# Expert outputs of a state-space and mixture-of-experts layer: scattered per tile to token order, in place of stored in sorted order and gathered

**Profile.** How to read it: one execution, slowest core, us unless ns; L and a number is a source line. 1 busy time by engine, 2 the same in 40 slices (tenths; PEclk the granted TensorE clock), 3 DMA queues, 4 the chain that set the end, 5 groups by cost and what they waited for, 6 DMA issues and landing times. The chain is left out here.

```text
span 475.4 us, 11853 instructions
## 1 busy us (share of the span) xinstructions
PE 420.9 (89%) x3387; PEld 370.2 (78%) x3387; DVE 394.6 (83%) x666; ACT 317.3 (67%) x898; POOL 236.0 (50%) x272
## 2 busy tenths in 40 slices
PE   1047999999999899999899999899998999799991
PEld 1035788887999899999899999899996555478881
DVE  6989666775659999999999999999972359994997
ACT  2686799998776677777566557565556566426873
POOL 4595777777414222222262354544222777766730
PEclk9999899999899999999999999999999999989997
DMA  9997334623221122212322135332212819188544
GB/s 237 259 413 262 102 116 113 182 75 85 80 55 36 30 45 44 43 34 44 71 57 44 34 91 136 87 73 46 44 39 42 224 52 229 51 228 215 162 128 132
DMA packets 111415, 52.77 MB, mean 111 GB/s; under 512 B 48880, under 2 KB 106392, under 8 KB 111384
## 3 DMA queue, kind: packets, MB, share of 16 engines
q1 hardware_dynamic: 106328, 43.48, 35.0%
q0 software_dynamic: 4096, 8.40, 5.9%
q10 hardware_dynamic: 960, 0.52, 0.4%
HBM read 28.12 MB, written 24.25 MB: 110 GB/s over the span
## 5 line engine op out<-in xcount | busy, mean ns | idle before, releaser
L1444 PE MATMUL PS<-AR 128*128 128x128 f32 x1184 | 140.1, 277 | 3.3 <-ACT AR L766 3.3
L1444 PEld LDWEIGHTS PS<-AR 128*128 128x128 f32 x1184 | 136.8, 194 | 3.9 <-ACT AR L766 3.8
L766 ACT ACTIVATE AR<-PS,VC 128x256 f32<-128x256 f32 x296 | 112.1, 490 | 4.3 <-PE PS L1432 3.1
L1430 PE MATMUL PS<-XT,RR 128*128 128x256 f32 x296 | 86.0, 291 | 3.8 <-POOL XT L579 3.5
L1431 PE MATMUL PS<-XT,RR 128*128 128x256 f32 x296 | 82.6, 279 | 0.0
L1432 PE MATMUL PS<-XT,RR 128*128 128x256 f32 x296 | 82.5, 279 | 0.0
L579 POOL TENSOR_TENSOR XT<-XTF,XT 128x256 fp32r<-128x256 f32 x35 | 31.3, 895 | 96.1 <-ACT XT L743 96.1
L573 POOL DMA_INDIRECT sorted_tokens<-RA,posi x64 | 63.3, 989 | 23.1 <-issue 10.6
L603 POOL TENSOR_TENSOR AR<-AR,b2p 128x256 f32 x37 | 32.9, 890 | 55.8 <-ACT AR L779 52.9
L1430 PEld LDWEIGHTS PS<-XT,RR 128*128 128x128 f32 x296 | 55.7, 188 | 5.5 <-POOL XT L579 5.2
L779 ACT ACTIVATE AR<-PS 128x128 f32 x74 | 16.6, 275 | 63.8 <-PE PS L1444 59.5
(11 more groups left out here) (230 smaller groups left out, 856.3 us busy)
## 6 DMA issues: line engine op xcount, KB each, us to landing
sorted_tokens<-AR SPq DMA_DIRECT2D x10, 512.0 KB, 5.9
XSIN<-sorted_tokens SPq DMA_DIRECT2D x160, 32.0 KB
sorted_outputs<-AR SPq DMA_DIRECT2D x37, 128.0 KB, 1.9
RA<-in_L_attn_x_dram SPq DMA_DIRECT2D x8, 512.0 KB, 8.2
normalised_tokens<-RA SPq DMA_DIRECT2D x16, 256.0 KB, 2.6
RB<-normalised_tokens SPq DMA_DIRECT2D x8, 512.0 KB, 7.1
AR<-in_L_ffn_W_dram SPq DMA_DIRECT2D x15, 256.0 KB, 3.2
out_dram<-RB SPq DMA_DIRECT2D x7, 512.0 KB, 3.3
```

The source lines that it names most:

```text
L766: nc.scalar.activation(HID[n][:, k, :], ps[2 * n + k // 2][:, (k % 2) * FT:(k % 2 + 1) * FT], ACT.Relu, bias=B1C[:, e, k:k + 1]).then_inc( ...
L1430: T.matmul(bank, W1h[slot][:, w], XT[:, 0:FT], start=True, stop=False)
L1444: ins = T.matmul(ps[5 + h][:, 0:D], HID[n][:, k, h * P:(h + 1) * P], W2S[slot][:, k, :], start=(n == 0 and k == 0), stop=(n == 1 and k == ...
```

**Starting point.**

| what | value |
| --- | --- |
| median of 3 runs (lowest, highest) | 476.3 us (475.16, 478.68) |
| the profiled execution | 477.18 us, span 475.4 us |
| TensorE, VectorE, ScalarE, GpSimd busy, whole span | 420.9, 394.6, 317.3, 236.0 us |
| 0 to 55 us (load, normalise, sort): TensorE, VectorE, GpSimd busy | 23.5, 45.0, 35.3 us |
| 55 to 150 us (chunks, first tiles) | 92.9, 65.5, 59.3 us |
| 150 to 364 us (tiles) | 207.6, 198.6, 76.1 us |
| 364 to 410 us (recurrence) | 43.9, 31.4, 32.9 us |
| 410 to 475 us (projection, normalisation, output) | 53.0, 54.1, 32.5 us |

**Task.**

```python
xn = _layernorm(x)
# branch 1: projections, gate with a 3-tap convolution, diagonal recurrence, output projection
u = xn @ W_x.T + b_x; g = sigmoid(xn @ W_g.T + b_g)
u = u * g + (conv(u) + conv_b) * (1 - g)
dt = clip(mean(softplus(xn @ W_dt.T + b_dt)), 0.001, 2.0)
A = -softplus(A_raw); A_d = exp(A * dt); B_d = (A_d - 1) / (A + 1e-6) * B_ssm
new = A_d * carry + B_d * u_t; y_t = sum_s(new * C_ssm)      # scan over 256 steps
attn = layernorm(xn + y @ W_out.T + b_out) * ln_g + ln_b
# branch 2: expert pair (h, h+1) by the token's first two features
h = mod(int(xn[:, 0] + xn[:, 1]), 8)
ffn = sum over e in (h, (h + 1) % 8) of 0.5 * (relu(xn @ W1[e] + b1[e]) @ W2[e] + b2[e])
out = x + attn + ffn
```

**Change tried.** The sorted table's rows grow from 128 to 144 floats; the 129th word of each scattered row is the token's number, which an iota puts beside the tokens in SBUF. Padding rows hold numbers past the end of the token-order table. Each tile loads its 256 numbers as well. GpSimd no longer adds the bias in place for a plain store: it makes the low part of tile i + 2 first, then copies tile i's numbers, adds the bias from one buffer to another, scatters both halves of the tile to the token-order table, and waits until they have landed. The two output buffers become one in and one out. The 64 gathers go; eight plain loads of 512 KB read the table in the last stage, and four additions of x come earlier there (pieces 3, 4, 5, 6 of the recurrence, before 5, 9, 12, 14). The clearing of the padded output rows goes. The chunk loops of ScalarE and VectorE are written out.

```diff
-        xs_dram = nc.dram_tensor("sorted_tokens", [ROWS, D], F32).ap()
-        ys_dram = nc.dram_tensor("sorted_outputs", [ROWS, D], F32).ap()
+        xs_dram = nc.dram_tensor("sorted_tokens", [ROWS, DX], F32).ap()
+        yt_dram = nc.dram_tensor("expert_outputs", [NTOK + NDUMP, D], F32).ap()
...
-        YSB = AR[:, 8 * CH:9 * CH]
+        YIN = AR[:, 8 * CH:8 * CH + FT].rearrange("p (h d) -> p h d", h=FH)
+        YOUT = AR[:, 8 * CH + FT:9 * CH].rearrange("p (h d) -> p h d", h=FH)
...
# SyncE
+                ids = xs_i[t] if isinstance(t, int) else xs_i[bass.ds(t, 1)].rearrange("o p h d -> p (o h) d")
+                sp.dma_start(id_slot(t).rearrange("p (h o) -> p h o", o=1), ids, allow_slow_non_contiguous=True).then_inc(s_ids, 16)
...
                     load_tile(i + 3)
-                    sp.wait_ge(s_yad, i + 1)
+                    sp.wait_ge(s_idc, i + 1)
                     sp.sem_inc(s_step2, 1)
-                    sp.wait_ge(s_yst, i * 16 + 32)
-                    sp.sem_inc(s_step2, 1)
-                    sp.dma_start(ys_v[bass.ds(i, 1)].rearrange("o p h d -> p (o h) d"), tile_of(YSB, i)).then_inc(s_yst, 16)
...
             for n in range(NAR):
                 load_x(n)
+            sp.wait_ge(s_osc, bounds[E] * (16 * FH))
+            sp.sem_inc(s_step2, 1)
+            for n in range(NB8):
+                load_base(n)
...
# GpSimd
-                    nc.gpsimd.indirect_dma_start(out=xs_dram, in_=XN[:, t, :], in_offset=None,
+                    nc.gpsimd.indirect_dma_start(out=xs_dram, in_=RA[:, t * DI:t * DI + DX], in_offset=None,
...
                 if g >= 1:
-                    pool.wait_ge(s_yad, bounds[g])
+                    pool.wait_ge(s_yad, bounds[g] + 1)
...
                 with pool.Fori(bounds[g], bounds[g + 1]) as i:
-                    pool.wait_ge(s_ysb, i + 2)
-                    nc.gpsimd.tensor_tensor(tile_of(YSB, i), tile_of(YSB, i), b2p[:, :].rearrange("p (o d) -> p o d", o=1).broadcast_to([P, FH, D]),
-                                            ALU.add).then_inc(s_yad, 1)
                     with pool.If(i >= NLOW - 2):
                         with pool.If(i < bounds[E] - 1):
                             low_part(i + 2)
+                    pool.wait_ge(s_ids, i * 16 + 16)
+                    nc.gpsimd.tensor_copy(idx[:, :], id_slot(i)).then_inc(s_idc, 1)
+                    pool.wait_ge(s_ysb, i + 2)
+                    nc.gpsimd.tensor_tensor(YOUT, YIN, b2p[:, :].rearrange("p (o d) -> p o d", o=1).broadcast_to([P, FH, D]),
+                                            ALU.add).then_inc(s_yad, 1)
+                    pool.wait_ge(s_idc, i + 1)
+                    pool.sem_inc(s_step, 1)
+                    pool.wait_ge(s_yad, i + 2)
+                    pool.sem_inc(s_step, 1)
+                    for h in range(FH):
+                        nc.gpsimd.indirect_dma_start(out=yt_dram, in_=YOUT[:, h, :], in_offset=None,
+                                                     out_offset=bass.IndirectOffsetOnAxis(ap=idx[:, h:h + 1], axis=0)
+                                                     ).then_inc(s_osc, 16)
+                    pool.wait_ge(s_osc, i * (16 * FH) + 16 * FH)
+                    pool.sem_inc(s_step, 1)
...
-            for n in range(NB8):
-                for t in range(TB8):
-                    k = n * TB8 + t
...
-                    nc.gpsimd.indirect_dma_start(out=GA[n][:, t, :], out_offset=None, in_=ys_dram,
...
# ScalarE
-            with act.Fori(1, NCH // 2 - 1) as i:
+            for i in range(1, NCH // 2 - 1):
...
                     act.wait_ge(s_m2, i + 1)
-                    act.wait_ge(s_yst, i * 16 + 16)
+                    act.wait_ge(s_yad, i + 1)
                     for h in range(FH):
-                        ins = nc.scalar.activation(YSB[:, bass.ds((i & 1) * FT + h * D, D)], ps[5 + h][:, 0:D], ACT.Copy, scale=0.5)
+                        ins = nc.scalar.activation(YIN[:, h, :], ps[5 + h][:, 0:D], ACT.Copy, scale=0.5)
...
# VectorE
-            with dve.Fori(1, NCH // 2 - 1) as i:
+            for i in range(1, NCH // 2 - 1):
...
             def add_x(n):
-                dve.wait_ge(s_gat[n], 16 * TB8)
+                dve.wait_ge(s_gat[n], 16)
...
-            XQ = (DPB - 3, DPB + 1, DPB + 4, DPB + 6)
+            XQ = (DPB - 5, DPB - 4, DPB - 3, DPB - 2)
```

More of the change, by code:

```diff
@@ L44, in ssm_moe_layer @@
     ROWS = (MAXT + 3) * FT
+    DX = 144
+    DI = D + 1
+    ZR = 2 * 512 // DX
+    NDUMP = ZR * P
+    assert ROWS % NDUMP == 0
+    NZ = ROWS // NDUMP
     PIECES = [0, NT // 8, NT // 2, NT]
@@ L62, in sem @@
             return ctx.enter_context(nc.semaphore(name))
-        xs_dram = nc.dram_tensor("sorted_tokens", [ROWS, D], F32).ap()
-        ys_dram = nc.dram_tensor("sorted_outputs", [ROWS, D], F32).ap()
+        xs_dram = nc.dram_tensor("sorted_tokens", [ROWS, DX], F32).ap()
+        yt_dram = nc.dram_tensor("expert_outputs", [NTOK + NDUMP, D], F32).ap()
         xn_dram = nc.dram_tensor("normalised_tokens", [NTOK, D], F32).ap()
-        RA = sb("RA", [P, NTOK])
+        RA = sb("RA", [P, (NT - 1) * DI + DX])
         RB = sb("RB", [P, HB, NTOK])
         RC = sb("RC", [P, HB, NTOK])
-        XN = RA[:, :].rearrange("p (t d) -> p t d", d=D)
-        UT = [RA[:, :].rearrange("p (g c) -> p g c", g=NG), RC[:, 0, :].rearrange("p (g c) -> p g c", g=NG)]
-        YT = [RC[:, 1, :], RA[:, :]]
+        XNI = RA[:, 0:NT * DI].rearrange("p (t d) -> p t d", d=DI)
+        XN = XNI[:, :, 0:D]
+        TOKEN = RA[:, 0:NT * DI].bitcast(I32).rearrange("p (t d) -> p t d", d=DI)[:, :, D]
+        UT = [RA[:, 0:NTOK].rearrange("p (g c) -> p g c", g=NG), RC[:, 0, :].rearrange("p (g c) -> p g c", g=NG)]
+        YT = [RC[:, 1, :], RA[:, 0:NTOK]]
         INTRA = RB[:, 0, 0:NTOK // 2].rearrange("p (g m) -> p g m", m=2 * Q)
@@ L117, in ssm_moe_layer @@
         XSIN = sb("XSIN", [P, 2 * FT])
-        YSB = AR[:, 8 * CH:9 * CH]
+        YIN = AR[:, 8 * CH:8 * CH + FT].rearrange("p (h d) -> p h d", h=FH)
+        YOUT = AR[:, 8 * CH + FT:9 * CH].rearrange("p (h d) -> p h d", h=FH)
         TG = AR[:, 9 * CH:11 * CH]
         identity = sb("identity", [P, P])
-        vrows = sb("vrows", [8 + E * KB, P])
+        bor = sb("bor", [P, D])
+        vrows = bor[0:8 + E * KB, :]
         VC = sb("VC", [P, 8 + E * KB])
@@ L135, in ssm_moe_layer @@
         bo = sb("bo", [P, D])
-        bor = sb("bor", [P, D])
         bop = sb("bop", [P, D], BF16)
@@ L156, in ssm_moe_layer @@
         tsi = sb("tsi", [P, E], I32)
+        NID = 4
+        idr = sb("idr", [P, NID * FH], I32)
+        idx = sb("idx", [P, FH], I32)
         consts = sb("consts", [P, 4])
@@ L276, in ssm_moe_layer @@
         s_fill = sem("sorted_tokens_cleared")
-        s_fily = sem("sorted_outputs_cleared")
         s_wo = sem("out_weights_ready")
@@ L321, in ssm_moe_layer @@
         s_yad = sem("expert_bias_added")
-        s_yst = sem("expert_output_stored")
+        s_tok = sem("token_numbers_ready")
+        s_ids = sem("token_numbers_of_tile_loaded")
+        s_idc = sem("token_numbers_of_tile_in_place")
+        s_osc = sem("expert_output_scattered")
         s_inj = sem("injection_ready")
@@ L328, in ssm_moe_layer @@
         s_ytr = sem("y_piece_transposed")
-        s_gat = [sem(f"expert_outputs_gathered_{n}") for n in range(NB8)]
+        s_gat = [sem(f"expert_outputs_loaded_{n}") for n in range(NB8)]
         s_xr = [sem(f"x_reloaded_{n}") for n in range(NB8)]
@@ L341, in ssm_moe_layer @@
         xn_v = xn_dram.rearrange("(t p) d -> p t d", p=P)
[L342 to L349, removed]
+        xs_v = xs_dram[:, 0:D].rearrange("(t k b) (q a) -> q t b k a", k=FT // Q, b=Q, q=NQ)
+        xs_i = xs_dram.bitcast(I32).rearrange("(t h p) d -> t p h d", h=FH, p=P)[:, :, :, D:D + 1]
+        yt_v = yt_dram[0:NTOK, :].rearrange("(t p) d -> p t d", p=P)
+        xs_z = xs_dram.rearrange("(a p r) d -> a p (r d)", p=P, r=ZR)
         small = [(vrows[0:2, :], b_x.rearrange("(b p) -> b p", p=P)), (vrows[2:4, :], b_g.rearrange("(b p) -> b p", p=P)),
@@ L364, in slot, with id_slot @@
             return bass.ds((i & 1) * FT, FT)
-        def tile_of(region, i):
-            return region[:, slot(i)].rearrange("p (h d) -> p h d", h=FH)
+        def id_slot(i):
+            return idr[:, bass.ds((i & (NID - 1)) * FH, FH)]
         def gate_cols(n):
@@ L382, in _ @@
         def _(sp):
-            sp.sem_inc(s_yst, 32)
             for q in range(8):
@@ L390, in _ @@
             for n in range(NZ):
[L391 to L397, removed]
+                sp.dma_start(xs_z[n], ZERO[:, 0:ZR * DX]).then_inc(s_fill, 16)
             for k in range(2):
@@ L436, in _ @@
             sp.wait_ge(s_fill, 16 * NZ)
-            sp.wait_ge(s_fily, 16 * NY)
             for s in range(2):
@@ L441, in _ @@
             sp.wait_ge(s_xs, 16 * NQ)
+            sp.wait_ge(s_ids, 16)
             load_tile(1)
@@ L447, in _ @@
             sp.wait_ge(s_xs, 2 * 16 * NQ)
+            sp.wait_ge(s_ids, 2 * 16)
```

(27 more changed lines are left out.)

**Forecast.** TensorE was taken to set the tile stage's pace, 6.37 us per steady tile. From 476 us, steady tiles added 5, borders 14 and the last stage took off 3: 492 us, range 477 to 507.

**Effect.** New time over old: 1.1471, so slower.

| | kernel before | kernel changed |
| --- | --- | --- |
| median (lowest, highest) of 10 runs each | 477.77 us (474.77, 480.08) | 547.84 us (545.44, 549.08) |
| span of the profiled execution | 475.4 us | 544.1 us |

The ratio is 1.1471, with a 95% interval of 1.1436 to 1.1507: slower by 70 us. It was forecast slower, but at 492 us, and the measured time is far outside the range.

What follows compares the result with a forecast made beforehand.

Steps and rivals of the forecast that it cites:

- the borders: Seven expert borders in the tile stage: split and bias preparations start after the landing, about 9.4 us, 2 us more each, 14 us.
- the chain on GpSimd: Tile stage: low part, number copy, bias add, two scatters and the landing wait run serially between one low part and the next.
- The written-out chunk loops: Chunk loops of ScalarE and VectorE: they give nothing, since TensorE is busy 92.9 of 95 us there.
- the end stage: Last stage: gathers go without gain, additions move earlier, base loads may come late; entered as -3 us in the sum.
- the moved additions: Last stage: three of four 1.19 us additions move ahead of the stretch where VectorE is full, worth about 3.5 us.
- late base loads: Last stage: base loads that come late may take 1 us back from the gain.
- the steady cycle: Steady tiles: GpSimd cycle of 5.8 or 6.7 us against 6.37, adding 0 to 0.35 us on some 26 tiles, say 5 us.
- The copy: GpSimd, after the low part: a small copy of the token numbers, estimated at about 0.2 us.
- the loop with its conditions: GpSimd's tile cycle: loop and conditions, estimated at 0.4 us.
- the longer variant: GpSimd's steady cycle: the 2.4 us landing counts from the end of the scatter's issue, giving 6.7 us; from the start, 5.8.

**Why the time was 548 and not 492 us.**

**The main cause.** The change made the expert outputs' way to DRAM a part of the serial chain that feeds TensorE. Per tile GpSimd made a low part, copied the token numbers, added the bias, issued two scatters and then stood until they had landed before it made the next low part. On steady tiles (those away from a border between expert pairs) low parts came 8.07 us apart on the mean, where they had come 6.60 us apart. With a second output buffer, so that the landing was waited for only ahead of the next tile's scatters, and with all scatters kept, the kernel took 501.85 us in place of 547.84: 46 of the 70 us are that wait, and steady tiles were back at 6.68 us. Moving the one wait behind the next low part, with no new buffer, gave 504.76 us. Of the remaining 24 us, 23 lie at the borders between expert pairs.

**Where the prediction was right.** It named the chain on GpSimd and the borders as the two places of a loss, and the end stage as a small gain. The written-out chunk loops gave nothing that shows, as forecast: the first low part of the tile stage starts at 135.8 us where it started at 136.2. The end stage went from 114.6 to 112.3 us (-2.3, where the forecast had 3.5 off for the moved additions and 1 back for late base loads), but that agreement is in part luck. From the first recurrence step to the end the kernel gained 6.0 us (109.3 to 103.4), over twice the forecast, and ahead of that step it lost 3.6 us (5.4 to 8.9 us from the last low part), a wait for a late tile load that the forecast did not have. How much of the 6.0 us is the moved additions, and how much the gathers that are gone, no run here shows.

**Step that failed: the steady cycle, sized at 5.8 to 6.7 us and priced at 5 us in all.** It measured 8.07 us on the mean of 27 intervals, 39.7 us more in sum than before (217.9 against 178.2). Two terms were missing. The first is a gap of 0.79 us between the bias addition and the first scatter, where GpSimd passes two waits; the sum had nothing for it. With it the undisturbed cycle is 7.13 us: 0.66 low part, 0.14 copy, 0.74 bias, 0.79 gap, 1.00 and 0.96 issues with 0.30 between, 2.54 from the end of the second issue to the next low part. The second is stretching: 8.07 - 7.13 = 0.94 us a tile. On the mean of the 27 tiles the way from the copy to the bias is 0.40 us longer than undisturbed, the first issue 0.21, the way from the low part to the copy 0.17 and the second issue 0.09; the landing is not (2.54). The sum took every GpSimd step at its shortest, though in the trace of before 19 of the 72 low parts and bias additions took 1.0 to 1.7 us. There this cost little, since GpSimd waited anyway; in a chain that sets the pace each stretch counts. The error of 1.4 us in the cycle (8.07 against 6.7) is 37 us on 27 tiles.

Two terms of that sum were estimates with no row behind them. The copy, put at 0.2 us, took 0.18 us undisturbed and up to 1.18; the loop with its conditions, put at 0.4, lies inside the 2.54 us, and no run shows it by itself.

The prediction left open whether the landing of a scatter counts from the issue's start or from its end. By its terms the next step would start 1.8 us after the issue's end in the one case and 2.8 in the other. It started 2.5 us after the end on steady tiles, so nearer to the longer variant, and 1.6 to 2.2 us after it at borders, where the next instruction stands behind the loop. The Trainium skill, "Perfetto Trace Analysis", section "DMA Instruction — SWDGE (GPSIMD)", says that the profile's end of such an instruction is the end of descriptor generation and not of the data's movement; this trace agrees, with 0.96 us for the row and more than 1.6 us from its end to the release.

The stretched steps coincide with VectorE instructions that read two SBUF tensors: in one tile a number copy that took 1.18 us ended at 202.58, beside this step, which ended at 202.53:

```profile
200.91 1.62 DVE L1072 SCALAR_TENSOR_TENSOR AR<-RB,cwn,AR 128x1020 f32<-128x1020 f32 x1
```

All eleven copies of 1.17 or 1.18 us ended 0.04 to 0.05 us after such a step. Near the end of the stage, where VectorE ran only a 0.45 us transposition per tile, the copy took 0.18. Two tensors read are not the whole of it: at 409.86 a low part took 1.16 us beside VectorE steps that read one. The Trainium skill, "GPSIMD Engine Reference", section "Specifications", states that GpSimd shares its SBUF interfaces with VectorE and contends with instructions that read two SBUF inputs. The trace agrees, with these eleven; no run here took VectorE's work away to show it.

**Step that failed: the borders, sized at 9.4 us and 14 us in all.** They measured 11.2 us on the mean, 31.8 us more in sum (78.1 against 46.3). The 9.4 us stood against one border of 7.37 us, so that each was to cost 2 us more; the seven of before took 6.6 us on the mean, and each cost 4.5 us more. The prediction had the split of the next expert's weights start only after the landing, as it did, but let TensorE starve for the low part behind it alone. TensorE also waits for the split itself, which at a border behind a run of one tile started 6.8 us after the low part where it was 0.7, and at three borders this wait was 14.2 us together. The further back the split at such a border, the longer the borders on the mean: 0.7 us, and 6.6 us per border, before; 2.0 and 7.2 with the scatters replaced by a plain store and the weights loaded earlier; 4.6 and 9.7 with two output buffers and the same earlier loads; 6.8 and 11.2 in the change. The step from two buffers to the plain store, both with early weights, takes 17.4 us from the borders and 12.4 us from the kernel's time; it takes the issues of the scatters away, and their transfers with them.

A third effect was not foreseen at all: SyncE waits for the copy of the token numbers at the end of each tile, and that copy comes after a later tile's low part, so that at the borders of one-tile runs the next weights are requested too late. In the changed kernel the longer delay of the scatters covers it, though barely. At one border ScalarE waited for the weights and ended its copy of them at 346.32 us, 0.57 us before GpSimd started the split, which had waited for a landing (346.89):

```profile
345.69 0.63 ACT L774 ACTIVATE RR<-RAWX 128x512 fp32r<-128x512 f32 x1 [2.72 <-DMA RAWX<-in_L_ffn_W_dram]
```

With the scatters replaced by a plain store, which leaves out the token order (499.17 us), late weights held three borders at 12 us though the split stood only 1.9 us behind the low part; with the weights loaded ahead of that wait as well, and the store issued a tile later, the kernel took 484.31 us.

**What stays open.** From 484.31 us to the kernel before there are still 5.6 us, with an interval of 0.9 to 2.6%. In the profiled executions steady tiles lose 3.6 us, borders 4.4 and the way from the last low part to the first recurrence step 4.5, and the rest gains 5.6; no run took the losses apart.

**What to carry to other kernels.**

Before putting an asynchronous transfer into an engine's loop, ask what the engine does after its wait: a wait for completion at the loop's end blocks everything that comes next, also work with nothing to do with the buffer. Put it directly ahead of the instruction that overwrites the buffer, where here 43 of 70 us came back with no new memory. And when an engine with slack is about to become the one that sets the pace, size its cycle with the durations seen under load and with the gaps between dependent instructions, not with the shortest ones; its busy share (55% here) says nothing, since the wait is not busy time.

**What the runs showed of the hardware.**

TensorE's granted clock fell at borders. At one, after TensorE's wait of 4.30 us for the split of the next weights, which ended at 348.20, the changed kernel's first 2.6 us of matmuls ran at 0.50, the 1.2 GHz level, 0.21 us apart (0.115 in steady tiles, at 1.00, the 2.4 GHz level). Columns: stretch, its length, busy time with the number of instructions (TensorE's matmuls, its weight loads, VectorE, ScalarE, GpSimd), granted clock, share and rate of the transfers.

```profile
342.20:348.20 6.00, 1.70 (x15) 1.49 (x13) 0.41 (x2) 2.53 (x7) 3.31 (x4) 0.82 0.57 144
348.20:350.80 2.60, 2.60 (x12) 2.60 (x13) 2.43 (x8) 0.84 (x2) 1.12 (x3) 0.50 0.03 6
```

The kernel before held 1.00 over a border (288.7 to 296.0 us, TensorE busy for 7.29 of 7.30 us). So the wait at this border cost more than its length: about 1.1 us more for these twelve matmuls, which are spaced 0.21 in place of 0.115 us.
